# Last two rotations of the last tile but one ahead of the last second layer, and a routing computation cut into twelve pieces

### What is the reference?

```python
xn = layernorm(x)                                   # x: 4 batches x 512 tokens x 128
# attention part: h = affine layernorm of xn
lin = linear_attention(h)                           # elu features
win = window_attention(h, rel_bias)                 # 16 heads of 8, 65 positions, softmax
gate = sigmoid(relu(cat(lin, win, h) @ wg1 + bg1) @ wg2 + bg2)
attn = (gate * lin + (1 - gate) * win) @ wo + bo + xn
# feed-forward part, f = affine layernorm of xn
abel = gelu(f @ abel_w + abel_b)
logits = f @ gate_w_moe + gate_b_moe
tw, ti = top_k(logits, 2); tw = softmax(tw)         # 8 experts, two for each token
moe = sum over the two picked e of tw * (gelu(f @ w1[e] + b1[e]) @ w2[e] + b2[e])
nonabel = moe @ (expm(gens[0]) @ expm(gens[1]) @ expm(gens[2]))
g = sigmoid(cat(abel, nonabel) @ mix_w + mix_b)
out = x + attn + xn + abel * (1 - g) + nonabel * g
```

### What does the change do?

In the last round but one of the tile loop, both halves of the rotation of tile 13 are issued ahead of the second layer of tile 14 instead of behind it, on PE, and the two copies to `yo` ahead of the bias of tile 14, on DVE. The routing generator yields eleven times instead of six, and is called in steps 2 to 5 of batch 0 and in all eight of batch 1, instead of steps 2 to 4 and 0 to 3. The three operations that make the weights of the two picks now follow the copy of the ranks; the exponential that they need is issued at step 7 instead of step 4 on ACT.

```diff
@@ -1089,13 +1089,13 @@
                 if u == 0:
                     te.wait_ge(s["proj_added"], 1)
                     project(NB - 1, 6)
-                if u == NTILE:
-                    second_layer(u - 1)
                 if u >= 2:
                     rotated(u - 2, 0)
-                if 1 <= u < NTILE:
+                if u == NTILE:
+                    rotated(u - 2, 1)
+                if 1 <= u <= NTILE:
                     second_layer(u - 1)
-                if u >= 2:
+                if u >= 2 and u != NTILE:
                     rotated(u - 2, 1)
                 if u < 3 * NB:
                     if u >= 1:
@@ -1330,7 +1330,7 @@
                         high_keys(b + 2)
                 if b == NB - 1 and 1 <= p <= 3:
                     gate_relu(p - 1, 0)
-                if n == 4:
+                if n == 7:
                     act.wait_ge(s["b1s"], 1)
                     A(r1[:, 4, :], r1[:, 3, :], ACT.Exp).then_inc(s["b1s"], 1)
 
@@ -1536,6 +1536,7 @@
                     link(V.tensor_reduce(m, src, AX.X, ALU.max))
                     link(V.tensor_tensor(L(3), src, col(m), ALU.is_equal))
                     link(V.tensor_tensor(L(4), L(3), L(0), ALU.mult))
+                    yield
                     link(V.tensor_reduce(R(2), L(4), AX.X, ALU.min))
                     link(V.tensor_tensor(first, L(4), col(R(2)), ALU.is_equal))
                     if k == 0:
@@ -1544,17 +1545,17 @@
                         link(V.tensor_tensor(L(5), src, L(3), ALU.add))
                         src = L(5)
                 V.tensor_tensor(R(3), R(1), R(0), ALU.subtract).then_inc(s["b1s"], 1)
+                V.tensor_tensor(onehot, L(1), L(2), ALU.add).then_inc(s["onehot_made"], 1)
                 yield
-                V.tensor_tensor(onehot, L(1), L(2), ALU.add).then_inc(s["onehot_made"], 1)
+
+                dve.wait_ge(s["rank_ps"], 1)
+                dve.wait_ge(s["order_made"], 3)
+                V.tensor_copy(rank, ps[:, 7, 0:(NT + 1) * E]).then_inc(s["rank_taken"], 1)
+                yield
                 dve.wait_ge(s["b1s"], 2)
                 link(V.tensor_scalar(R(5), R(4), 1.0, None, ALU.add))
                 link(V.reciprocal(R(6), R(5)))
                 link(V.tensor_tensor(R(7), R(4), R(6), ALU.mult))
-                yield
-
-                dve.wait_ge(s["rank_ps"], 1)
-                dve.wait_ge(s["order_made"], 3)
-                V.tensor_copy(rank, ps[:, 7, 0:(NT + 1) * E]).then_inc(s["rank_taken"], 1)
                 yield
                 dve.wait_ge(s["rank_taken"], 1)
                 cnt = rank[:, NT * E:(NT + 1) * E].rearrange("p (e k) -> p e k", k=1).broadcast_to((P, E, TB))
@@ -1578,6 +1581,8 @@
                 for k in range(NPICK):
                     link(V.tensor_tensor(L(4 + k), L(1 + k), L(3), ALU.mult))
                     link(V.tensor_reduce(R(2 + k), L(4 + k), AX.X, ALU.add))
+                    if k == 0:
+                        yield
                 for k in range(NPICK):
                     last = V.tensor_copy(slot_of[:, k, :], R(2 + k))
                 last.then_inc(s["slots_made"], 1)
@@ -1799,7 +1804,7 @@
                         dve.wait_ge(s["logit_ps"], 1)
                         V.tensor_tensor(logit[:, :, :], ps[:, 5, 0:NT * E].rearrange("p (t e) -> p t e", e=E),
                                         rowb[:, 3 * P:3 * P + E].rearrange("p (t e) -> p t e", t=1).broadcast_to((P, NT, E)), ALU.add).then_inc(s["logit_made"], 1)
-                    if b == 0 and 2 <= p <= 4 or b == 1 and p <= 3:
+                    if b == 0 and 2 <= p <= 5 or b == 1:
                         next(route, None)
                     if b + 2 < NB:
                         if p == 4 and b == 0:
@@ -1852,10 +1857,10 @@
                 if u == 0:
                     dve.wait_ge(s["residual_biased"], NB)
                     add_projection(3, 6)
-                if u == NTILE:
-                    y_biased(u - 1)
                 if u >= 2:
                     rows_turned(u - 2, 0)
+                if u == NTILE:
+                    rows_turned(u - 2, 1)
                 if u < NTILE:
                     for j in range(2):
                         dve.wait_ge(s["hidh_done"], 2 * u + j + 1)
```

### What does the profiler show before the change?

One profiled execution on the slowest core, in us unless ns is written; L12 is line 12 of the kernel. 1 busy time (PEld: TensorE's weight loads), 2 busy tenths in 40 slices (PEclk: granted clock), 3 DMA queues, 4 the chain that ended last, 5 costly groups with the idle time before them and its releaser, 6 DMA issues.

```text
span 403.0 us, 6897 instructions
## 1 busy us (share of the span) xinstructions
PE 299.3 (74%) x2343; PEld 237.2 (59%) x2343; DVE 282.4 (70%) x589; ACT 248.5 (62%) x394; POOL 240.2 (60%) x266
## 2 busy tenths in 40 slices
PE   1274589968676768776699996999999999995000
PEld 0152357857465656665566874678888888884000
DVE  3896952798479964686443568989898988973057
ACT  3288435776487675864653674799788888880000
POOL 7017685478765997988989770005455455466840
PEclk9996957898898886999899998999999999999555
DMA  7959439683500056100004126114455464311353
GB/s 168 173 145 235 112 104 160 130 108 98 145 0 7 2 161 180 38 29 31 28 34 136 42 60 158 53 52 132 123 138 165 119 151 131 85 41 46 87 156 104
DMA packets 46098, 40.99 MB, mean 102 GB/s; under 512 B 6000, under 2 KB 39265, under 8 KB 46064
## 3 DMA queue, kind: packets, MB, share of 16 engines
q1 hardware_dynamic: 35198, 30.51, 30.5%
q10 hardware_dynamic: 7922, 3.97, 6.1%
q0 software_dynamic: 2944, 6.08, 4.5%
HBM read 18.12 MB, written 12.14 MB: 75 GB/s over the span
## 4 chain that ended last, share of the span: by engine, by line
PE 38%; POOL 7%; DVE 7%; issue 4%; ACT 4%; DMA 3%; SPq 2%; DVEq 0%; POOLq 0%; ACTq 0%
POOL p L606 4%; PE ps L1053 3%; PE ps L1054 3%; PE ps L1055 3%; PE ps L1080 3%; PE ps L1036 3%; PE ps L1038 3%; PE ps L1037 3%; PE ps L1002 2%; DMA hidl<-expert_rows 2%; PE ps L865 1%; POOL slot_rows L587 1%; DVE back L1885 1%; SPq L303 1%; PE ps L806 1%
## 5 line engine op out<-in xcount | busy, mean ns | idle before, releaser
L644 POOL DMA_INDIRECT expert_rows<-yo,xt x60 | 58.5, 975 | 77.5 <-DVE yo L1846 66.8
L606 POOL TENSOR_TENSOR p<-pe,p 128x512 f16<-128x512 f32 x64 | 73.6, 1168 | 12.6 <-ACT pe L1306 6.7
L1591 DVE TENSOR_REDUCE nm<-ps 128x4 f32<-128x512 f32 x64 | 42.7, 687 | 28.8 <-PE ps L738 28.5
L1306 ACT ACTIVATE pe<-ps,small 128x512 f32<-128x512 f32 x64 | 44.0, 688 | 26.4 <-PE ps L764 26.1
L1306 ACT ACTIVATE p<-ps,small 128x512 f16<-128x512 f32 x64 | 44.0, 688 | 0.0
L1865 DVE TENSOR_TENSOR hidl<-ps,hidh 128x1024 fp32r<-128x1024 f32 x30 | 36.5, 1219 | 8.3 <-ACT hidh L1378 8.3
L735 PE MATMUL ps<-bs,identh 128*128 128x512 bf16 x64 | 28.6, 447 | 18.4 <-DVE nm L1591 10.4
L759 PE MATMUL ps<-idr,bt_r 128*128 128x256 f32 x128 | 36.8, 371 | 5.0 <-DMA q_even<-mvz 2.8
L1375 ACT ACTIVATE ps<-ps,bias 128x512 f32<-128x512 f32 x60 | 37.3, 661 | 0.7 <-PE ps L1038 0.5
L587 POOL DMA_INDIRECT slot_rows<-zst,rt_room x32 | 32.0, 999 | 8.7 <-issue 6.9
L1661 DVE TENSOR_REDUCE ot<-ps 64x72 f32<-64x216 f32 x64 | 24.2, 378 | 17.1 <-PE ps L782 16.6
(11 more groups left out here) (306 smaller groups left out, 832.3 us busy)
## 6 DMA issues: line engine op xcount, KB each, us to landing
wr<-in_w_cat SPq DMA_DIRECT2D x15, 512.0 KB, 3.7
slot_rows<-lin_t ACTq DMA_DIRECT2D x15, 258.0 KB, 6.4
xt<-slot_rows SPq DMA_DIRECT2D x15, 258.0 KB, 3.4
k<-ks SPq DMA_DIRECT2D x18, 128.0 KB, 2.4
q_even<-qz SPq DMA_DIRECT2D x6, 256.0 KB, 4.2
q_odd<-qz SPq DMA_DIRECT2D x6, 256.0 KB, 5.7
q_even<-qz SPq DMA_DIRECT2D x12, 128.0 KB, 2.4
q_odd<-qz SPq DMA_DIRECT2D x12, 128.0 KB, 3.1
```

The costliest lines, as they stand in the source:

```text
L606: nc.gpsimd.tensor_tensor(p2[:, n % 2, c], pe[:, n % 2, c], p1[:, n % 2, c], ALU.subtract).then_inc(s["p2_done"], 1)
L644: nc.gpsimd.indirect_dma_start(expert_rows, bass.IndirectOffsetOnAxis(ap=xt_i[:, t % XRING, i, P:P + 1], axis=0), yo[:, t % YRING, i, :], ...
L1306: A(buf[:, n % 2, g * 512:(g + 1) * 512].rearrange("p (i a c) -> p i a c", a=2, c=BQ), src, ACT.Exp, bias=small[:, 1:2]).then_inc(s[done], 1)
L1591: V.tensor_reduce(nm[:, h % 2, 4 * g:4 * g + 4, i4], ps[:, g, :].rearrange("p (i c) -> p i c", c=P), AX.X, ALU.max, negate=True).then_inc( ...
```

### How long did it take before?

| | before |
|---|---|
| time, median of 3 runs | 405.18 us (404.32 to 405.48) |
| profiled execution: own time | 404.78 us |
| profiled execution: span | 403.0 us |
| mean granted TensorE clock | 0.895 |
| PE busy | 299.3 us (74%) |
| DVE busy | 282.4 us (70%) |
| ACT busy | 248.5 us (62%) |
| POOL busy | 240.2 us (60%) |

### What did the forecast say?

The prediction took the vector engine as full in batch 1, its stretched steps delaying GpSimd and the transfers to batch 2. Terms 2.5 + 0.5 + 1.35 = 4.35 us gave 400.8 us, range 398.0 to 404.3.

### Faster or slower?

New time over old: 0.984, so faster.

The changed kernel takes 398.52 us (median of 4 runs, 397.99 to 399.17), against 404.75 us for the kernel before in the same comparison: a ratio of 0.984, 95% interval 0.9802 to 0.9878, or 6.2 us less.

The account below looks back on a forecast made before the run.

Parts of the forecast that it names:

- Batch 0's term: Batch 0: four DVE operations go behind the splitting of batch 2's queries, feeding batch 1's chain; 0.5 us, half of 0.9 us.
- the end's: Last tiles: with both rotations first, tile 13's rows are copied before GpSimd is free, closing the scatter gap; 1.35 us.
- batch 1's: Batch 1: routing moved behind step 3 brings the low part some 5 us sooner, cutting DVE's 5.04 us idle; 2.5 us.
- first link: Batch 1, steps 1 to 3: steps stretched by routing on the full vector engine delay GpSimd's low part of batch 3's queries.
- half of its 5 us: Batch 1: step 6 now carries routing too and makes the maxima later, so only 2.5 us was taken.
- The entry to batch 2: Batch 2's first scores wait for the maxima's transfer, ending at 152.23, sent only after batch 3's queries and keys.
- halving the gain on its way to batch 1: Batch 0: of the 0.9 us by which the split comes sooner, half, 0.5 us, was counted for batch 1.
- the gap that the prediction feared: Last tiles, case against: the delayed last second layer opens a gap in the scatters, 1 us; with later maxima, about 407 us.

### Why the prediction held, and where its steps were off

The forecast was 400.8 us (398.0 to 404.3); the kernel took 398.52, within the range. The direction was right; the gain was 6.2 us where 4.35 was forecast. Batch 0's term was too small, the end's was right, and batch 1's came near in size while its mechanism holds only in its first link.

**The main cause.** The shorter routing pieces take two waits out of GpSimd's stream, behind which there is hardly any slack left: from step 2 of batch 1 on, GpSimd of the kernel before works from 125.83 to 153.88 us with a single pause of 0.27. Its wait for DVE's split of batch 2's queries fell from 3.96 to 0.97 us, its wait in step 2 of batch 1 from 4.04 to 1.81. With the routing of batch 0 alone in its new pieces the kernel took 403.07 us (0.9951 of before), with batch 1's alone 401.25 (0.9914), with both 399.98 (0.9884). The rest of the gain, 1.3 us, is the closed gap in the scatters at the end.

**Batch 1, 2.5 us forecast from the removal of DVE's idle stretch ahead of batch 2.** The size came near, in part by luck. The stretch from batch 1's to batch 2's first maximum did shorten by 2.41 us in the profiled executions, and the idle time did fall from 5.04 to 1.26. The first link was right: the stretched steps delay GpSimd. The rest was not. That idle time is where DVE waits while GpSimd catches up and transfers land, and removing it is not what pays: with only the split of batch 3's queries and keys moved one step earlier, DVE's idle time fell to 0.63 us and the kernel took 404.38 us, 0.9994 of before. GpSimd then still had work of batch 1 to do, and it reached batch 2's first probabilities 4.03 us behind the first maximum instead of 0.55. What pays is GpSimd's wait in step 2. In the kernel before, a routing piece of six operations, 5.4 us, stood in step 1 of batch 1 ahead of DVE's copy of the maxima; PE's projection of batch 3's keys waits for that copy, and GpSimd for the high parts that ScalarE makes from the projection (4.04 us). The change puts a piece of three operations there, 3.1 us; with none there and batch 0's routing as before, the wait was 1.08 us.

The luck lies in two steps. The prediction had the low part of batch 3's queries come some 5 us sooner by batch 1's pieces. It came 4.81 us sooner (132.98 instead of 137.79), but 2.66 us of that came from batch 0, and only 2.15 from batch 1. And it took half of its 5 us, since routing in step 6 would make the maxima later. They were copied at 138.79 us instead of 142.08, and SP came to them at 143.77, so they held nothing up. An overestimate and a deduction without ground nearly cancelled.

**The entry to batch 2.** The prediction had the first scores wait for the maxima, which SP sends behind batch 3's queries and keys. The order was read rightly, its meaning only in part: batch 2's first step also computes scores with batch 3's queries and keys. With the maxima sent first in the kernel before, PE finished the first scores and then stood 4.47 us ahead of the scores with batch 3, and the kernel took 406.7 us (1.0047); the same edit in the changed kernel gave 401.03 us, with PE waiting 6.65 us for batch 3's keys. So the transfers do bind once they come later than now, but with them 5.2 us later batch 2's first maximum moved only 2.0 us: GpSimd's stream and the transfers end close together, and relieving one alone brought nothing.

**Batch 0, 0.5 us forecast.** This is the term that was mis-sized: batch 1's first maximum came 2.66 us earlier. The split of batch 2's queries started 2.73 us earlier, not 0.9. First, seven operations left the stretch ahead of it, not four: the three that end the second pick (87.50 to 88.24) go behind it too, 0.74 us more. Second, the remaining 1.1 us is the same operations running shorter in their new places, such as the scaling of the first pick's mask, 1.18 us before and 0.23 after. Third, halving the gain on its way to batch 1 was a guess. GpSimd had been idle for 3.96 us, waiting for that split, so the gain passed on nearly whole: the transfers behind the low part start at 92.01 us instead of 94.74.

**The end, 1.35 us forecast.** The gap in GpSimd's scatters ahead of tile 13 was to close. It did: the scatters from tile 12's second half on take 12.36 us instead of 13.68, and 12.35 against 13.68 with the rotations moved alone. In the whole time of that kernel (404.9 us, ratio 0.999, 0.9959 to 1.0022) it can't be seen, since the runs spread over 4.5 us. The delayed last second layer opened no gap in the changed kernel: its first rows were copied by 367.30 us, 0.95 us before the scatter that took them (0.5 was forecast). The margin is thin, though, and the gap that the prediction feared did open in one kernel: with the maxima sent first in the changed kernel, GpSimd waited 1.21 us ahead of tile 14, and the scatters took 13.25 us. PE's granted clock in the last second layer was 0.68 from 364 to 367 us there, against 1.00 in the changed kernel; one profiled execution doesn't show whether that alone opened the gap.

**Not settled.** The profiled executions differ by 6.8 us where the medians differ by 6.2. The read-back was 1.5 us shorter and the expert tiles 1.04 us longer (154.93 against 153.89 us); over all nine kernels the first took 5.8 to 7.9 us and the second 153.9 to 155.3, with the same code. They are taken for scatter, and its cause stays open. With batch 0's routing alone in its new pieces, batch 1 started 2.60 us earlier and batch 2 only 1.22; that loss lies within the 1.5 us by which kernels with the same routing in batch 1 differ there, and is not explained.

### What carries over to other kernels?

Idle time on a busy engine need not be the time to be won: look first for the engine whose stream has almost no pauses, and for the few waits in it. Work spread over the steps, so that no long piece stands ahead of one of those waits, gains time though no operation is removed. A prerequisite that comes last in program order is not the only one: before reordering transfers, list everything that the first step behind them reads. And a gain of 1.3 us at the end of a 400 us kernel that varies by 4 us is shown by the length of its own stretch in the trace, not by the whole time.

### What did the runs show of the hardware?

Some small VectorE operations on SBUF data end only when the GpSimd operation beside them ends. In the changed kernel's DVE timeline an operation on 128x8 elements takes 1.87 us, and the one behind it 1.08:

```profile
127.68 1.87 DVE L1569 TENSOR_TENSOR win_t<-win_t 128x8 f32<-128x8 f32 x1
129.58 1.08 DVE L1570 TENSOR_SCALAR win_t<-win_t 128x8 f32<-128x8 f32 x1
```

while GpSimd's timeline has:

```profile
126.92 2.61 POOL L514 TENSOR_TENSOR vaug<-win_t,vaug 128x1024 bf16<-128x1024 f32 x1
129.49 2.26 POOL L606 TENSOR_TENSOR p<-pe,p 128x512 f16<-128x512 f32 x2
```

The first VectorE operation ends at 129.55, with the GpSimd operation (129.53); the second at 130.66, about where the first of the next two GpSimd operations ends (129.49 and half of 2.26, 130.62). The reduction to 128x8 elements just ahead of them took 0.20 us (127.44 to 127.64), inside the same GpSimd operation, so not every operation is held up. The Trainium skill, "SBUF — State Buffer", section "SBUF: two separate sides", says that VectorE and GpSimd share a pair of SBUF ports, which the one that starts first holds for its whole instruction while the other blocks; on VectorE's side that goes for instructions in a 2-port mode, and for those with two SBUF inputs while GpSimd reads SBUF. The trace agrees for the first of the two operations, which has two SBUF inputs, by its end, and for the reduction, which has one, by its 0.20 us. That the second one ran in a 2-port mode isn't shown here. So what a small routing operation costs depends on where it falls beside GpSimd: nine routing operations took 5.34 us in one version of this kernel and six of them 5.36 us in another, and the scaling of the mask 1.18 us in one place and 0.23 in another. A difference of DVE times between two versions can't be had from a count of operations.
